# Layer 2 of a four-layer sequence kernel: operands made one stage ahead, denominators inverted eight to a partition, store awaited one sequence later

**Profile.** How to read it: one execution, slowest core, us unless ns; L and a number is a source line. 1 busy time by engine, 2 the same in 40 slices (tenths; PEclk the granted TensorE clock), 3 DMA queues, 4 the chain that set the end, 5 groups by cost and what they waited for, 6 DMA issues and landing times. The chain is left out here.

```text
span 3695.5 us, 50581 instructions
## 1 busy us (share of the span) xinstructions
PE 3274.7 (89%) x18322; PEld 2349.5 (64%) x18322; DVE 1997.1 (54%) x3358; ACT 1494.3 (40%) x2706; POOL 771.8 (21%) x724
## 2 busy tenths in 40 slices
PE   7896989889889888889898699898998979999998
PEld 4554745876459754687457664645556458888887
DVE  4345844668446764459545565674756643333333
ACT  2321144421444134441344247465564634444443
POOL 1121500653007420265004410101001011111111
PEclk9897999999999999999999899999999989999999
DMA  5102100201011100111002101000010040000000
GB/s 183 48 34 70 46 1 1 78 32 39 1 31 47 47 23 1 51 40 35 23 1 70 66 1 13 13 2 24 2 23 3 2 167 12 12 12 17 7 7 12
DMA packets 175604, 119.82 MB, mean 32 GB/s; under 512 B 116609, under 2 KB 157825, under 8 KB 171905
## 3 DMA queue, kind: packets, MB, share of 16 engines
q1 hardware_dynamic: 175360, 116.54, 10.7%
HBM read 99.18 MB, written 28.31 MB: 34 GB/s over the span
## 5 line engine op out<-in xcount | busy, mean ns | idle before, releaser
L874 POOL TENSOR_TENSOR l2c_rlo<-l2c_routed,l2c_rhi 128x512 fp32r<-128x512 f32 x256 | 347.1, 1369 | 914.5 <-ACT l2c_rhi L900 875.6
L1410 ACT ACTIVATE l3b_prob<-sums 128x512 f32<-128x512 f32 (+3 forms) x768 | 333.3, 493 | 203.7 <-PE sums L1343 164.6
L1659 PE MATMUL sums<-l_uhi,l_h 128*128 128x512 f32 x1024 | 405.8, 396 | 0.0
L1659 PE MATMUL sums<-l_ulo,l_h 128*128 128x512 f32 x1024 | 405.6, 396 | 0.0
L806 DVE TENSOR_REDUCE l2b_mx<-sums 128x1 fp32r<-128x1024 f32 (+7 forms) x256 | 193.0, 757 | 315.7 <-PE sums L687 313.8
L713 PE MATMUL sums<-l2b_prob,l_vx 128*128 128x512 f32 (+3 forms) x768 | 309.3, 513 | 38.6 <-DVE l_oT L798 23.8
L743 ACT ACTIVATE l2b_prob<-sums 128x512 f32<-128x512 f32 (+3 forms) x384 | 181.2, 489 | 316.2 <-PE sums L704 311.5
L984 PE MATMUL sums<-l2c_ohi,l2c_rhi 128*128 128x256 f32 x1024 | 295.8, 289 | 12.7 <-POOL l2c_rlo L874 11.8
L984 PE MATMUL sums<-l2c_ohi,l2c_rlo 128*128 128x256 f32 x1024 | 293.4, 287 | 0.0
L984 PE MATMUL sums<-l2c_olo,l2c_rhi 128*128 128x256 f32 x1024 | 293.3, 286 | 0.0
L1338 PE MATMUL sums<-l_qst,l_kst 64*128 64x512 f32 (+3 forms) x768 | 279.0, 428 | 14.9 <-ACT l3b_prob L1410 6.4
(11 more groups left out here) (259 smaller groups left out, 7513.6 us busy)
## 6 DMA issues: line engine op xcount, KB each, us to landing
l_ve<-ve SPq DMA_DIRECT2D x34, 512.0 KB, 3.8
l_oe<-oe SPq DMA_DIRECT2D x16, 1024.0 KB, 6.0
l2c_word<-weights_copy SPq DMA_DIRECT2D x32, 352.0 KB, 3.9
sb_nx<-sums SPq DMA_DIRECT2D x10, 1024.0 KB, 5.6
weights_copy<-h SPq DMA_DIRECT2D x2, 4096.0 KB, 25.7
l_qst<-l3b_peak SPq DMA_DIRECT2D x512, 0.5 KB, 2.0
l_h<-weights_copy SPq DMA_DIRECT2D x2, 4096.0 KB, 23.5
sb_nx<-tokens SPq DMA_DIRECT2D x5, 1024.0 KB, 5.3
```

The source lines that it names most:

```text
L874: pool.tensor_tensor(rlo[:, i % RT, :], routed[:, i % RT, :], rhi[:, i % RT, :].bitcast(F32), ALU.subtract).then_inc(s.routed_lo, 1)
L1410: act.activation(prob[:, i % RB, j, a, 0:hi - lo], bank(m.ps, part % SCORE, 0, hi - lo), ACT.Exp, scale=SCALE1).then_inc(s.exp_ready, 1)
L1659: run(lambda out, a, x, first, last: pe.matmul(out, a, x, start=first, stop=last))
```

**Starting point.**

| | before |
|---|---|
| median of three runs | 3691.53 us |
| the profiled execution, its own time | 3697.23 us |
| its span in the profile | 3695.5 us |
| TensorE matmul busy | 3274.7 us (89%) |
| VectorE busy | 1997.1 us (54%) |
| ScalarE busy | 1494.3 us (40%) |
| GpSimd busy | 771.8 us (21%) |
| mean granted TensorE clock | 0.942 |

**Reference program.**

```
def _L0_ffn_ref(x, w_q, w_k, w_gate, value_experts, output_experts):
    q, k = heads(x @ w_q), heads(x @ w_k)
    gates = sigmoid(heads(x @ w_gate))                    # (b, 8 heads, n, 8 experts)
    gm = one_hot(argmax(gates, -1), 8) * gates
    values = einsum('bhne,ehdk,bnd->bhnk', gm, value_experts, x)
    attn = softmax(where(causal, (q * 0.125) @ k.T, lowest), -1)
    out = einsum('bhij,bhjk->bhik', attn, values)
    return einsum('bhne,ehkd,bhnk->bhnd', gm, output_experts, out).sum(1)
```

**Patch.** In the output block of one sequence, the next sequence is normed, turned, its gate logits and gates are made, and its input and the first value experts are split. In the value block, the gates are split and turned and the first keys and queries are projected. In the attention block, the first output experts are split and the first three masked blocks are made. The gates are no longer divided; instead each head's output is. Its row of 1024 denominators goes by DMA into eight columns of 128 partitions, is inverted there, goes to DRAM and comes back spread over 64 partitions, and GpSimd multiplies (for the last pair VectorE, in the output block). ScalarE copies output and denominators of a head at once, where VectorE and ScalarE had copied one each. The value experts lie with the expert innermost. The mask ring of the output block has three banks for four, the weight check has 16 chunks for 8, and the store of a sequence is awaited in the next value block. The last pass prefetches layer 3's first sequence. Set-up moves from VectorE to GpSimd or ScalarE.

```diff
+    def first_value_hi(act):
+        act.copy(vhi[:, 0, :, :], ve[:, 0, :, :]).then_inc(s1.ve_hi, 1)
...
@@ values, tensor: first operands stand ready, gates and first projections in between
-                entry_transpose(pe, m, s)
-                for t in range(NT): ... gate logits
                 for n, (h, t) in enumerate(order):
+                    if n in TURN_AT:
+                        turn_gates(TURN_AT[n])
+                    if n in PROJECT_AT:
+                        project(pe, 0, PROJECT_AT[n])
...
-                dve.tensor_reduce(vx[:, t, h, vcol(h)], vm[:, n % VM, :].rearrange("p (e k) -> p k e", e=NE), AX_X, ALU.add)
+                dve.tensor_reduce(vx[:, t, h // 2, vin(h)], by_key(vm[:, n % VM, :]), AX_X, ALU.add)
...
+                    if n == COPY_AT:
+                        pool.wait_ge(st.y_out, STORED)
+                        entry_residual(pool, m, s)
@@ attention
-                def den_out(h):      # ScalarE, beside head_out of VectorE
-                    act.copy(den[den_row(h), h % 2, :], bank(m.ps, PV, 0, T, den_row(h))).then_inc(s.den_read, 1)
-                def head_out(h):     # VectorE
-                    dve.tensor_copy(oT[vcol(h), h // 2, :], bank(m.ps, PV, 0, T, vcol(h))).then_inc(s.o_read, 1)
+                def head_out(h):     # ScalarE
+                    act.wait_ge(s.pv_mm, NT * (h + 1))
+                    if h >= 2:
+                        act.wait_ge(s.o_ready, h - 1)
+                    act.copy(od[:, h % 2, :], bank(m.ps, PV, 0, T)).then_inc(s.o_read, 1)
+                    if 0 <= over < DIVIDED and k == TURNED:
+                        dve.wait_ge(s.den_in, 16 * (over + 1))
+                        dve.reciprocal(denp[:, over % 2, :], denp[:, over % 2, :]).then_inc(s.den_turned, 1)
+                for h in range(DIVIDED):     # GpSimd
+                    pool.wait_ge(s.rden_in, 16 * (h + 1))
+                    pool.tensor_tensor(oT[vcol(h), h // 2, :], od[vcol(h), h % 2, :], rden[vcol(h), :], ALU.mult).then_inc(s.o_ready, 1)
+                    if x in MASK_AT:             # TensorE
+                        mask(pe, MASK_AT[x])
+                    if x in ROUTE_AT:            # VectorE
+                        route(dve, ROUTE_AT[x])
@@ output, vector
-                expert_lo(0, 0)
-                expert_lo(0, 1)
-                step(dve.reciprocal(rden[:, :], bank(m.ps, 4, 0, NT * H0)))
-                ... gates divided, split in high and low
-                for i, (c, e, n) in enumerate(blocks):
+                for i in range(AHEAD, len(blocks)):
+                    route(dve, i)
+                    if i == STATS_AT:
+                        fetch_stats(dve, m, sf)
+                    if i == NORM_FROM:
+                        fetch_rstd(dve, m, sf)
+                    if NORM_FROM < i <= NORM_FROM + NT:
+                        fetch_scale(dve, m, sf, i - NORM_FROM - 1)
+                    if i in x_lo_at:
+                        x_lo(dve, x_lo_at[i])
+                    if 0 <= i - GATES_FROM < len(gates):
+                        gates[i - GATES_FROM]()
+                    if i in value_lo_at:
+                        first_value_lo(dve, value_lo_at[i])
@@ output, tensor
+                    if i in turn_at:
+                        pe.wait_ge(sf.nx_ready, turn_at[i] + 1)
+                        entry_turn(pe, turn_at[i])
+                    if i == LOGITS_AT:
+                        gate_logits(pe)
@@ output, sync
-                store(sp, s, m.x, dst[b])
+                for t in range(0, NT, 2):
+                    sp.wait_ge(s.y_ready, t + 2)
+                    sp.dma_start(dst[b][:, t:t + 2, :], m.x[:, t:t + 2, :]).then_inc(st.y_out, 16)
```

More of the change, by code:

```diff
@@ L160, in _ @@
         def _(sp):
-            fetch_load(sp, m, s, src)
+            if src is not None:
+                fetch_load(sp, m, s, src)
             load(sp)
+        @block.tensor
+        def _(pe):
+            if by_tensor:
+                by_tensor(pe)
         @block.vector
         def _(dve):
-            fetch_stats(dve, m, s)
-            fetch_norm(dve, m, s)
-            prepare(dve)
+            if begin:
+                begin(dve)
+            if src is not None:
+                fetch_stats(dve, m, s)
+                fetch_norm(dve, m, s)
+            if by_vector:
+                by_vector(dve)
         @block.scalar
         def _(act):
-            fetch_sd(act, m, s)
+            if src is not None:
+                fetch_sd(act, m, s)
+            if by_scalar:
+                by_scalar(act)
+        @block.gpsimd
+        def _(pool):
+            if by_pool:
+                by_pool(pool)
     with nc.Block() as block:
@@ L250, in layer1 @@
     den = sb("den", [P, NT, 2])
-    ld = signals(nc, ctx, "l1_load", "weights ones hb")
+    ld = signals(nc, ctx, "l1_load", "consts made masks weights ones hb")
     s0 = signals(nc, ctx, "l1_first", FETCH)
@@ L460, in load, with entry_turn @@
         sp.wait_ge(ld.weights, 16 * (len(pairs) + 2))
[L462 to L468, removed]
+    ENTRY = 7
+    def entry_turn(pe, t):
+        if t:
+            pe.wait_ge(s4.xT_ready, t)
+        for c in range(KC):
+            last = pe.transpose(bank(m.ps, ENTRY, c * P, (c + 1) * P), m.nx[:, t, c * P:(c + 1) * P], m.ident[:, :])
+        last.then_inc(s4.transposed, 1)
@@ new lines, in entry_take, with gate_logits @@
+    def entry_take(act, t):
+        act.wait_ge(s4.transposed, t + 1)
+        act.copy(xT[:, :, t * P:(t + 1) * P], bank(m.ps, ENTRY, 0, D).rearrange("p (c q) -> p c q", c=KC)).then_inc(s4.xT_ready, 1)
+    def gate_logits(pe):
+        pe.wait_ge(s4.xT_ready, NT)
+        for t in range(NT):
+            for c in range(KC):
+                last = pe.matmul(bank(m.ps, ENTRY, t * 64, t * 64 + 64), xT[:, c, t * P:(t + 1) * P], wg[:, c, :],
+                                 start=(c == 0), stop=(c == KC - 1))
+        last.then_inc(s4.logits, 1)
@@ new lines, in first_value_lo, with by_tensor, by_vector @@
+    def first_value_lo(dve, c):
+        if c == 0:
+            dve.wait_ge(s1.ve_hi, 1)
+        part = dve.tensor_tensor(vlo[:, 0, c, :], ve[:, 0, c, :], vhi[:, 0, c, :].bitcast(F32), ALU.subtract)
+        if c == KC - 1:
+            part.then_inc(s1.ve_lo, 1)
+    def by_tensor(pe):
+        for t in range(NT):
+            pe.wait_ge(s0.nx_ready, t + 1)
+            entry_turn(pe, t)
+        pe.wait_ge(ld.weights, 16 * 7)
+        gate_logits(pe)
+    def by_vector(dve):
+        gates = gate_steps(dve)
+        gates[0]()
+        for t in range(NT):
+            x_lo(dve, t)
+        for gate_step in gates[1:]:
+            gate_step()
+        for c in range(KC):
+            first_value_lo(dve, c)
@@ new lines, in by_scalar, with by_pool @@
+    def by_scalar(act):
+        for t in range(NT):
+            entry_take(act, t)
+        for t in range(NT):
+            x_hi(act, t)
+        gate_exp(act)
+        act.wait_ge(ld.weights, 16 * 7)
+        first_value_hi(act)
+    def by_pool(pool):
+        pool.memset(denp[:, :, :], 1.0).then_inc(st.y_out, STORED)
+        pool.memset(vx[:, :, :, :], 1.0).then_inc(ld.ones, 1)
+        pool.wait_ge(ld.weights, 16 * 7)
+        pool.tensor_copy(sel[:, :, :].rearrange("p n (a k) -> p (n a) k", a=2),
+                         pick[:, :].unsqueeze(2).to_broadcast([P, H0 * NE, DH0])).then_inc(ld.sel, 1)
@@ L472, in warm, with mask @@
             pe.matmul(bank(m.ps, at), sel[:, 0, :], sel[:, 0:HALF // P, :], start=True, stop=True)
[L474 to L482, removed]
+    def mask(pe, i):
+        c, e, n = blocks[i]
+        pe.matmul(bank(m.ps, mask_bank(i)), sel[:, c * NE + e, :], gmT[:, n * HALF:(n + 1) * HALF],
+                  start=True, stop=True).then_inc(s3.mask_mm, 1)
@@ new lines, in route, with route_hi @@
+    def route(dve, i):
+        c, e, n = blocks[i]
+        dve.wait_ge(s3.mask_mm, i + 1)
+        if i >= RT:
+            dve.wait_ge(s3.routed_lo, i - RT + 1)
+        dve.tensor_tensor(routed[:, i % RT, :], oT[:, c, n * HALF:(n + 1) * HALF], bank(m.ps, mask_bank(i)),
+                          ALU.mult).then_inc(s3.routed, 1)
+    def route_hi(act, i):
+        act.wait_ge(s3.routed, i + 1)
+        if i >= RT:
+            act.wait_ge(s3.out_mm, i - RT + 1)
+        act.copy(rhi[:, i % RT, :], routed[:, i % RT, :]).then_inc(s3.routed_hi, 1)
@@ new lines, in route_lo, with project @@
+    def route_lo(pool, i):
+        pool.wait_ge(s3.routed_hi, i + 1)
+        if i >= RT:
+            pool.wait_ge(s3.out_mm, i - RT + 1)
+        pool.tensor_tensor(rlo[:, i % RT, :], routed[:, i % RT, :], rhi[:, i % RT, :].bitcast(F32),
+                           ALU.subtract).then_inc(s3.routed_lo, 1)
+    PROJ = 7
+    parts = [("k", 0), ("k", 1), ("q", 1), ("q", 0)]
+    def project(pe, c, j):
+        kind, n = parts[j]
+        if c or j:
+            pe.wait_ge(s2.qk_parts, 4 * c + j)
+        for kc in range(KC):
```

(117 more changed lines are left out.)

451 lines of the change are left out of this document (227 added, 224 removed).

**Outcome.** The kernel now needs 2.4% less time.

The changed kernel took 3603.38 us (median of 4 runs, 3602.32 to 3608.37); the kernel before, run beside it, 3695.30 us. The ratio is 0.9756, with a 95% interval of 0.9736 to 0.9776: 92 us faster. The forecast was 3610 us, range 3570 to 3660.

The account below looks back on a forecast made before the run. Layer 2 was taken as bound by TensorE inside blocks and chains of small steps at seams. Terms: 4 times 9.5, plus 3 times 3.5, plus 28, minus 20 and 7, about 50 us; 30 more, about 80: 3610 us, range 3570 to 3660.

Parts of the forecast that it names:

- a lump of 30 us: Set-up on idle engines, layer 3's prefetched start and a warmer TensorE clock with shorter gaps: 30 us more gained together.
- Attention to output: Seam from the last head's copy to the first output product, some 16 us: operands made ahead gain 9 to 10, four times.
- Output to the next values: Seam with 9.77 us idle, then 7.0 of turning and logits that only move: 3 to 4 us gained, three times.
- the one copy: Inside the blocks, TensorE waits 23.8 us for VectorE's head copies; ScalarE's single copy leaves a third, about 16 us gained.
- gates that are ready: Inside the blocks, TensorE waits 12.2 us in three waits for first masked values; ready gates remove these, about 12 us.
- VectorE's longer queue: In the output block, VectorE takes the next sequence's norm, gates and splits, reciprocal 3.35 us: a charge of 5 us a sequence.
- useless work in the last pass: The last pass turns and makes gates for nothing: a charge of 7 us.

**Why the prediction was right, and where not.**

The direction and the time were right (3603 us for 3610). But two of the terms were far too small, a lump of 30 us stood for something else than it named, and these errors cancelled: that the sum came so near is in part luck.

**What made the kernel faster.** Two things, by parts put back. With a finished head copied by VectorE and ScalarE as before, for ScalarE alone, the kernel took 3641 us: 38 us of the 92. With the first operands of all three blocks put back it took 3649 us: 46 us. Put back one at a time they cost 20 (first projections), 13 (first masked output blocks) and 11 us (the next sequence's gates and splits); for each of the last two, one execution in four was as fast as the changed kernel. The two sums make 84 of 92 us; they were not put back together. Two more effects were not put back, and they nearly cancel: gates that no longer wait for the denominators took 8.4 us off each of four seams, 34 us, and TensorE's waits in the output block grew by 37 us.

**Attention to output: 9 to 10 us gained, four times.** Right. The gap fell from 15.9 to 3.5 us, which is what was to be left, and the forecast took 3 of these 12.4 us off for masks and turning done elsewhere; that part was not measured apart. Only 4 of the 12.4 hang on the masked blocks made ahead (with these put back the gap was 7.5 us); the larger part comes from gates that no longer wait for the denominators.

**Output to the next values: 3 to 4 us, three times, since 7.0 us only move.** Right. The gap fell by 10 us a time, and turning and logits reappear in the output block, 3.1 and 3.7 us of products there. Put back ahead of the value products, this part cost 11 us.

**Inside the blocks: 16 us from the one copy, 12 us from gates that are ready.** The wait for the first masked values went, as said. The wait for a copied head fell by 10.8 us (23.8 to 13.0), less than the 16 forecast, but the copy was worth 38 us: this is the term that was mis-sized most. It counted one kind of wait, and neither the waits for the exponentials that come with it (9.2 us) nor the clock. With two engines copying again, TensorE was idle for 70.5 us of the four attention blocks in place of 47.3, and busy for 660.6 us in place of 639.1 with the same products: about half of the loss is waiting and half is slower products. After a wait of 2.98 us the granted clock was 0.50 and the next product took 1.19 us; after the 1.37 us that are left it stayed at 1.00 and the same product took 0.67 us. Not every such wait cost the clock: in the kernel before, three of eight waits of 2.98 us were followed by 1.00. The Trainium skill, in "TensorE: Matmul & The Clock Gate", Part 1, says that the throttled clock is the default state and activity releases it; the traces agree where the granted clock fell, at 0.50 behind the longer wait.

**Against it: 5 us a sequence for VectorE's longer queue, and 7 us of useless work in the last pass.** Mis-sized: TensorE's waits for split blocks rose from 11.8 to 48.8 us, 37 in place of 20. The reason given, long VectorE work such as the reciprocal, shows in the trace for a part of them. From the timeline of the kernel after:

```profile
1540.04 3.35 DVE L557 RECIPROCAL l_od<-l_od 128x512 f32<-128x512 f32 x1
...
1543.86 0.68 DVE L635 TENSOR_TENSOR l_vm<-l_oT,sums 128x512 f32<-128x512 f32 x1
...
1544.57 0.62 ACT L642 CAST l_qst<-l_vm 128x512 fp32r<-128x512 f32 x1 [3.79 <-DVE l_vm L635]
...
1545.27 2.27 POOL L648 TENSOR_TENSOR l_qrow<-l_vm,l_qst 128x512 fp32r<-128x512 f32 x1 [3.11 <-ACT l_qst L642]
...
1547.68 0.55 PE L1176 MATMUL sums<-l_ohi,l_qst 128*128 128x256 f32 x1 [2.58 <-POOL l_qrow L648]
```

VectorE masks the next block (L635) only behind the reciprocal of the gates; ScalarE and GpSimd wait for it, and TensorE for them. A wait of 2.6 us stands behind this reciprocal in each of the four sequences, 10 of the 48.8 us. The longest wait, 4.2 to 4.4 us a sequence, stands where ScalarE waits for the second pair's experts and VectorE for the next sequence and its statistics.

No run shortened the block. Half as many check chunks (3601.0 us), the statistics spread over eight blocks (3616.9 us), the second pair's experts loaded earlier (3603.7 us), and load and chunks together (3604.7 us) all left the output block at some 130 us or more. With that load moved, the wait of 4.4 us was gone and the time was the same. VectorE is busy for 105 of 131 us there, against 65 of 112. Which change would shorten the block stays open: the reciprocal was not moved, load and statistics were not moved together, and the ring of three mask banks was not widened. The last pass's useless turning and logits were not run apart.

**30 us for set-up, layer 3's start and a warmer clock.** This lump failed as a term. Set-up gained nothing that reaches layer 2 in the end: its first value product came 2.7 us later than before (356.4 us for 353.7), since the gates of the first sequence are now made before it and not beside it. With turning, gates and splits put back into the value block it came at 347.7 us, so set-up on idle engines was worth some 6 us and the gates made ahead took more than that. Layer 3's start gained about 3.4 us (TensorE's wait there 32.0, then 28.6). The warmer clock is real, but in attention it came with the copy above: TensorE was busy there for 659.4 us before, 660.6 with two copies and 639.1 after. What really stood behind the 30 us was a seam that the sum had left out: from values to attention the gap fell from 13.7 to 2.3 us, and the projections made ahead were worth 20 us.

**What to carry to other kernels.**

When an in-order TensorE waits for a buffer, ask which engine frees it and what stands in that engine's queue ahead of the freeing copy: here a copy that took 1.0 us on ScalarE, in place of 1.2 us on VectorE behind 1.4 us of splits, was worth 38 us. Price every wait of some microseconds with the slower products that follow it, read from the granted clock; here they were about half of the price. And work that only moves from a seam into a block where TensorE is busy pays for the idle time alone: a gap that fell by 10 us was worth 3 to 4, since 6.8 us of products moved. List all seams of a stage loop before summing.

**What the runs showed of the hardware.**

VectorE's instructions with both operands in SBUF stretch while GpSimd works. The compare of the weight check, with 352 words a partition, took 0.51 us where GpSimd had just stopped and up to 1.63 us where it ran (1.27 us in the mean); masking, with one operand in PSUM, took 0.68 us in both. From the timeline of the kernel after:

```profile
1477.34 0.51 DVE L1147 TENSOR_TENSOR l_vm<-l_vm,l2c_rounded 128x352 f32<-128x352 f32 x1
...
1488.07 2.62 POOL L648 TENSOR_TENSOR l_qrow<-l_vm,l_qst 128x512 fp32r<-128x512 f32 x2 [0.38 <-ACT l_qst L642]
...
1489.45 1.63 DVE L1147 TENSOR_TENSOR l_vm<-l_vm,l2c_rounded 128x352 f32<-128x352 f32 x1
1491.00 0.68 DVE L635 TENSOR_TENSOR l_vm<-l_oT,sums 128x512 f32<-128x512 f32 x1
```

So half the words did not halve the compare. By groups of lines, before and after (count, busy us, mean ns):

```profile
L943 DVE TENSOR_TENSOR l2c_word<-l2c_word,l2c_rounded 128x704 f32<-128x704 f32 x32 | 41.7, 1304 | 6.2 <-ACT l2c_rounded L906 6.2
```

```profile
L1147 DVE TENSOR_TENSOR l_vm<-l_vm,l2c_rounded 128x352 f32<-128x352 f32 x64 | 81.5, 1273 | 10.9 <-ACT l2c_rounded L1103 9.1
```

The Trainium skill, in "SBUF — State Buffer", section "Who interferes with whom", says that a VectorE instruction with two SBUF inputs contends with a GpSimd instruction that reads SBUF; the rows agree.

VectorE's sum over the experts, of the same size, took 1.074 us with the experts 64 words apart and 0.686 us with them side by side:

```profile
L569 DVE TENSOR_REDUCE l_vx<-l2a_vm 128x64 f32<-128x512 f32 x172 | 184.7, 1074 | 5.9
```

```profile
L776 DVE TENSOR_REDUCE l_vx<-l_vm 128x64 f32<-128x512 f32 x172 | 118.0, 686 | 5.9
```

That took 67 us off VectorE, and in the value block, where it had been busy for 92.3 of 94.9 us, it now is for 76.5 of 98.1, with TensorE busy throughout. No run put the old layout back, so what this is worth in time stays open.
